# Sinkhorn loop: the flag matmul behind the second product, and the latch ahead of the predicated copy

## What was changed

On TensorE the flag matmul with its two waits is issued after the second product instead of before it. On VectorE the latch and its wait for `moved_any` are issued after the second half's inversion, straight ahead of the wait and the semaphore increment that stand before the predicated copy. No instruction is added or removed.

```diff
             with pe.Fori(0, STEPS) as i:
                 products(i, bank[0], kr, 1, iz_ready, w_mm)
+                pe.wait_ge(kernels_made, 2)
+                products(i, bank[2], kcT, 0, iw_ready, z_mm)
                 pe.wait_ge(moved_ready, i + 1)
                 pe.wait_ge(active_done, i + 1)
                 mm(bank[4][:, 0:B], ones_bf[:], moved[:], start=True, stop=True).then_inc(moved_mm, 1)
-                pe.wait_ge(kernels_made, 2)
-                products(i, bank[2], kcT, 0, iw_ready, z_mm)
...
             with dve.Fori(0, STEPS) as i:
                 invert(i, 0)
+                invert(i, 1)
+
                 dve.wait_ge(any_done, i + 1)
                 v.tensor_scalar(active[:], moved_any[:], 0.5, active[:], ALU.is_gt, ALU.mult).then_inc(active_done, 1)
-                invert(i, 1)
-
                 dve.wait_ge(active_done, i + 2)
                 dve.sem_inc(commit_open, 1)
                 v.copy_predicated(kept[:], active[:].bitcast(I32).unsqueeze(2).broadcast_to([P, 2, B]),
```

## The computation

```python
K = jnp.exp(-M / MU)
K = K / jnp.maximum(K.sum(axis=(-2, -1), keepdims=True), EPS)
u, u_prev, v = r_, jnp.ones_like(r_), jnp.zeros_like(c_)
def step(carry, _):                       # 31 steps
    u, u_prev, v = carry
    diff = jnp.sqrt(jnp.sum((u - u_prev) ** 2, axis=-1))
    active = jnp.max(diff) > TOL
    v_new = c_ / jnp.maximum(jnp.einsum('bnm,bnk->bmk', K, u), EPS)
    u_new = r_ / jnp.maximum(jnp.einsum('bnm,bmk->bnk', K, v_new), EPS)
    u2 = jnp.where(active, u_new, u)
    v2 = jnp.where(active, v_new, v)
    up2 = jnp.where(active, u, u_prev)
    return ((u2, up2, v2), None)
P = u * K * jnp.swapaxes(v, -2, -1)
```

## The kernel as it stood

| what | us |
|---|---|
| time, median of 3 | 247.69 |
| the profiled execution's own time | 246.65 |
| its span | 244.9 |
| step 0: the first half's reciprocal | 17.40 to 17.60 |
| step 0: last kcT split ends | 17.23 |
| step 0: the flag matmul starts | 18.39 |
| step 0: the second product starts | 18.49 |
| the last step's predicated copy starts | 103.76 |
| a step near 84 us: end of the split of the second half (L880) | 84.19 |
| a step near 84 us: `moved_any` read out by ScalarE, ends | 82.85 |
| mean idle time of VectorE before the latch, 28 steps | 3.2 / 28 |

### Its profile

How to read it: one execution, slowest core, us unless ns; L and a number is a source line. 1 busy time by engine, 2 the same in 40 slices (tenths; PEclk the granted TensorE clock), 3 DMA queues, 4 the chain that set the end, 5 groups by cost and what they waited for, 6 DMA issues and landing times.

```text
span 244.9 us, 7151 instructions
## 1 busy us (share of the span) xinstructions
PE 167.9 (69%) x2312; PEld 130.3 (53%) x2312; DVE 158.8 (65%) x553; ACT 103.6 (42%) x284; POOL 133.5 (55%) x280
## 2 busy tenths in 40 slices
PE   0116666566665666598999999994847889995700
PEld 0115555555555555474666666764535378984500
DVE  0586676666766667748999999996675955552100
ACT  4841000010000100149899999998332205563400
POOL 3263333333333333589598977666130177888884
PEclk9999999999999999999999999998555999999965
DMA  7995869200000000000000000000002044234333
GB/s 183 250 388 45 35 35 31 9 0 0 0 0 0 0 0 0 0 3 1 3 0 3 0 3 0 4 1 0 3 0 72 14 95 102 33 44 47 32 34 30
DMA packets 10526, 9.18 MB, mean 37 GB/s; under 512 B 1312, under 2 KB 10016, under 8 KB 10256
## 3 DMA queue, kind: packets, MB, share of 16 engines
q1 hardware_dynamic: 6832, 6.51, 15.2%
q0 software_dynamic: 2640, 1.98, 7.0%
q10 hardware_dynamic: 1040, 0.52, 0.8%
HBM read 6.97 MB, written 3.02 MB: 41 GB/s over the span
## 4 chain that ended last, share of the span: by engine, by line
PE 29%; issue 27%; POOL 23%; DVE 10%; POOLq 4%; ACT 2%; DMA 2%; SPq 1%; DVEq 0%; ACTq 0%
PE bank L658 10%; POOL out_dram L491 9%; PE bank L669 4%; POOL u_now L403 3%; POOL u_diff L407 3%; POOL u_diff L405 3%; POOL u_prev L412 2%; POOL block_rows L481 2%; PE bank L684 2%; DMA modT_sb<-modT_dram 2%; PE bank L634 2%; PE bank L708 1%; POOLq L401 1%; PE bank L773 1%; DVE shifted L923 1%
## 5 line engine op out<-in xcount | busy, mean ns | idle before, releaser
L470 POOL TENSOR_TENSOR probsT<-probsT 128x512 f16<-128x512 f32 x32 | 37.0, 1160 | 14.3 <-ACT probsT L319 14.2
L619 PE MATMUL bank<-inv,kr 128*128 128x1 bf16 (+1 forms) x744 | 24.8, 166 | 22.6 <-DVE inv L877 16.7
L525 ACT ACTIVATE moved_each<-bank 128x8 f32<-128x8 f32 x31 | 5.5, 178 | 76.1 <-PE bank L628 76.1
L619 PEld LDWEIGHTS bank<-inv,kr 128*128 128x128 bf16 x744 | 22.2, 104 | 25.2 <-DVE inv L877 19.2
L319 ACT ACTIVATE probsT<-bank 128x512 f16<-128x512 f32 x64 | 34.7, 604 | 0.0
L658 PE MATMUL bank<-kT_head,qT_group 128*128 128x512 f32 x64 | 34.0, 616 | 0.7 <-DVE shifted L923 0.7
L403 POOL TENSOR_TENSOR u_now<-r_sb,inv 128x8 f32<-128x8 f32 x31 | 7.2, 231 | 41.4 <-DVE inv L877 39.6
L491 POOL DMA_INDIRECT out_dram<-block_out,scatter_index x15 | 23.5, 1570 | 4.6 <-issue 4.6
L669 PEld LDWEIGHTS bank<-ident,probs 128*128 128x128 f32 x128 | 15.7, 141 | 18.0 <-ACT probs L554 9.1
L481 POOL DMA_INDIRECT block_rows<-token_rows_dram,gather_index x15 | 14.7, 980 | 18.3 <-DVE gather_index L1045 14.0
L619 PE MATMUL bank<-inv,kcT 128*128 128x1 bf16 (+1 forms) x744 | 24.2, 165 | 0.0
(11 more groups left out here) (191 smaller groups left out, 342.6 us busy)
## 6 DMA issues: line engine op xcount, KB each, us to landing
gu_sb<-gate_up_dram SPq DMA_DIRECT2D x1, 2304.0 KB, 10.1
down_sb<-down_dram SPq DMA_DIRECT2D x1, 1152.0 KB, 12.4
out_dram<-zero_row_dram SPq DMA_DIRECT2D x1, 960.0 KB, 37.8
token_rows_dram<-rows SPq DMA_DIRECT2D x2, 258.0 KB, 3.9
xT_sb<-xT_dram ACTq DMA_DIRECT2D x1, 512.0 KB, 5.0
x_sb<-x_dram SPq DMA_DIRECT2D x2, 256.0 KB, 4.6
out_dram<-y_sb SPq DMA_DIRECT2D x2, 256.0 KB, 2.5
block_rows<-token_rows_dram,gather_index POOLq DMA_INDIRECT x15, 3.1
```

The lines of the kernel that those rows point to most:

```text
L470: g.tensor_tensor(probsT16[:, t % RING, 1], probsT[:, t % RING], probsT16[:, t % RING, 0], ALU.subtract).then_inc(split_done, 1)
L619: last = mm(out[:, COLS * b:COLS * b + PARTS - k], upper(matrix[:, k, b, :]), upper(inv[:, side, 0:PARTS - k, b:b + 1]).rearrange("p k b - ...
```

## Timing with the edit

The kernel now needs 1.9% more time.

| | before | after |
|---|---|---|
| median us (6 runs each) | 247.73 (247.25 to 248.35) | 252.40 (251.72 to 252.84) |
| ratio to before, 95% interval | | 1.0186 (1.0164 to 1.0208) |
| the profiled execution's own time, span | 246.65, 244.9 | 252.63, 250.9 |
| mean step, second scan of step 0 to that of step 30, over 30 | 2.783 | 2.956 |

The account below looks back on a forecast made before the run. The loop was taken as bound by a chain of scan, reciprocal, product, scan. 31 x (0.16 - 0.06) = +3.1, -0.8 for step 0, +0.3 for the last copy: +2.6 us, 250.3 us, between 246.0 and 253.0.

Parts of the forecast that it names:

- latch term: VectorE ahead of the predicated copy: the wait for the latch makes the scan 0.1 to 0.25 us later, taken as 0.16.
- flag term: TensorE, first half of each step: moving the flag matmul makes it like the second half, about 0.06 us less.
- The terms that come once: Step 0's second product starts earlier, 0.8 us less; the latch ahead of the last copy, 0.3 us more.
- the way to the other side: VectorE's increment and way back hide behind latch and copy: 31 x 0.06 + 0.5 saved, 245.3 us; chance of faster 0.25.

## Looking back

### Why the prediction was right in its direction and its latch term, and wrong in its flag term

**The cause.** The kernel became slower, 247.73 to 252.40 us, because the predicated copy now stands right behind the latch (VectorE's update of `active`), whose result it waits for, and the wait sits in a semaphore increment that VectorE's sequencer executes. The increment starts only when the latch has ended; then come the copy and the loop's way back (the counter, the branch and the next step's first register instructions), and the next step's scan, VectorE's first operation of a step, starts 0.21 us behind the end of the product that it used to follow by 0.04. With the copy reading a constant mask, so that it needs no wait, and the latch left in its new place, a step takes 2.783 us, as before the change, against 2.956 after it, and the kernel 246.74 us. One more increment behind the copy, which gives the engine no work, makes a step 0.094 us longer after the change: the scan waits for the sequencer.

**The latch's term was right.** It was forecast that the latch's work fits into VectorE's idle time, and that the wait, increment and way back would set the scan late by 0.1 to 0.25 us, taken as 0.16. The second half went from 1.36 to 1.53 us; the mean step grew by 0.173 us. It comes out of two numbers: the copy starts 1.13 us behind the half's scan instead of 0.91, 0.23 later, and the way back had 0.06 us to spare before.

That 0.16 came so near is in part luck. It was picked inside a range, and the pieces missed both ways. The way from the latch's end to the copy was put at 0.22 us after GpSimd's and measured 0.15. The way back was put at 0.25 after GpSimd's and measured 0.39, counted from the copy's start. And the latch starts 0.09 us before the last split, the operation that makes the third bf16 part of the inverse, has ended (84.57, where the split ends at 84.66), which nothing in the forecast had and which makes the loss smaller.

The 0.15 us are mostly the increment. With a small memset on VectorE in place of the increment, carrying the same wait, the copy starts 0.04 us behind the latch's end, a step takes 2.834 us and the kernel 248.49.

The Trainium skill, page "Perfetto Trace Analysis", section "Per-engine timelines", says that a sequencer-only instruction sits out its semaphore wait in the sequencer, which fetches the next one only after it has executed and pushed its update. The trace agrees: the increment starts 0.04 us behind the latch's end, the copy 0.15 us behind it, and nothing of the way back comes ahead of the copy. The same section says that a VectorE instruction waits in a queue of its own while the sequencer goes on. By that, the way back would have run ahead, while the latch was still at work, when the memset carried the wait. It did not: its first instruction started 0.05 us behind the latch's end, and the scan still came 0.37 us behind the copy's start. Here the measurement decides.

**The flag's term failed.** The step that was wrong is "Moving the flag matmul makes the first half like the second: about 0.06 us less in each step", which put -1.9 us into the sum. The flag matmul is the one that adds the flags of `moved`; it stood ahead of the second product. The first half took 1.42 us before and 1.43 after. The two halves do differ by 0.06 us, but not by the flag matmul: it ran in a gap of 0.15 us between the reciprocal's end and the second product that is there without it. That product waits for two semaphores, of which one, for the split of `kcT`, is satisfied for good in step 0. With that wait taken out of the loop and put once ahead of it, the gap was 0.06 us, the first half 1.37 and the kernel took 251.49 us against 252.40, although its loop began 1.15 us later. Where there are two waits, the one for the reciprocal is an instruction of its own on TensorE's sequencer, of 0.051 us, and the product is issued behind it. So a difference between two halves was put down to the one instruction that was seen in it, while the timeline has no row for the sequencer's. The trace of before does have that semaphore instruction, once a step, under the line of the wait (L617).

**The terms that come once were right.** Step 0, forecast as 0.8 us less, gave 0.74; the longer way to the last copy, forecast as 0.3 us more, gave 0.37. That the flag would be in time held too: `moved_any` is read out by 84.09 and the latch starts at 84.57.

**The sum.** Forecast +2.6 us, measured +4.7. With the flag's term at nothing and all else as forecast the sum would have been 31 x 0.16 - 0.8 + 0.3 = +4.5; with the measured sizes it is 30 x 0.173 - 0.74 + 0.37 = +4.8. So nearly all of the miss is the flag's term. The range, 246.0 to 253.0, held the 252.4, near its upper end.

**What the way to the other side got wrong.** It was that increment and way back hide behind latch and copy. With the wait for the latch between them they did not: one more increment behind the copy makes a step 0.094 us longer after the change, and 0.038 before it, where 0.06 us were to spare. With the wait gone they did hide, at 2.783 us a step.

### What to carry to other kernels

In a loop of steps this short, count what a sequencer does as a chain of its own: a wait that was satisfied long ago costs nothing until the instruction that satisfies it is put right ahead of it, and then everything that follows in the sequencer, the way back of the loop too, moves behind it. Idle time of an engine is room for its work and not for such a wait. Before a gap in a row is put down to the instruction that stands in it, look for a second wait on the instruction behind it, look in the trace for the sequencer's instructions of that line, and try the wait alone.

### What the runs showed of the hardware that was not expected

- Of two waits on one product, the one that ends last was an instruction of the sequencer, of 0.051 us, and the product started 0.15 us behind its true releaser; with that wait alone, carried by the weight load, it was 0.06. Where the load carried the wait that ends last, as at the flag matmul before the change, two waits cost nothing to be seen.
- A VectorE operation that waited for a semaphore held the sequencer: its next instruction started 0.01 to 0.02 us behind the operation's own start, at a step's second scan after over 0.5 us of waiting and at both reciprocals. Its waits compare with a value computed from the step number; others were not tried.
- A semaphore increment alone on VectorE takes 0.09 to 0.10 us of its sequencer (the step grew by 0.094 us where nothing hid it), though its own record is 0.021 us long and the chain has the rest as "issue". Ahead of the copy and with no wait it cost nothing, as it ran beside the latch.
- From the start of the loop's last VectorE operation, the copy, to the first of the next step there are 0.39 us with the increment ahead of the copy and 0.37 with the memset. The trace has the compare-and-branch in it at 0.056 us on VectorE, and 0.14 us pass from its end to the sequencer's next instruction; on TensorE its record is 0.208 us long. The Trainium skill, page "Advanced Engine Details and Errata", section "Control Flow Timing", puts a compare-and-branch at about 108 ns. The records differ from that on both engines, and the measurement decides.
- The idle time ahead of a scan was put down to TensorE in every kernel, also where the product had ended 0.21 us before the scan (after the change), 0.08 (with the memset) and 0.29 (with the longer way back). The distance from the product's end, as the profile models it, to the scan is 0.03 to 0.04 us where TensorE is the true releaser, and tells them apart.
